# Context, weights, scales and vectors laid out turned ahead of the launch

### What does this kernel compute?

```python
x = x + mlstm(ln(x), ctx, ctx, igate, fgate)      # 8 heads; gates from concat(x, ctx, ctx) @ kernel
x = x + moe(ln(x), gate_w, gate_b, w1, b1, w2, b2)  # 8 experts, top 2, capacity 320
x = x + attention(ln(x), ctx, Wq, bq, Wv, bv)
x = x + qlora_ffn(ln(x), qweights, scales, biases, lora_a, lora_b, gamma, beta)

# in qlora_ffn, for each of 6 linear layers
w = (q / 7.5 - 1.0) * repeat(scale, 16, axis=1)   # [out, in]
y = x @ w.T + bias + (x @ lora_a.T) @ lora_b.T
```

### What does the change do?

The host hands over the context, the quantised weights, their scales and the second factors transposed, and the bias and norm vectors as columns. The kernel loads the turned context beside the plain one, and each row of scales to 16 partitions. The loads are put in another order, the first tiles of `x` in two parts. VectorE makes the scaled weight in one operation, and adds it in a further operation to the product of the factors, which is all that TensorE computes of a weight. The turns of `x` get four accumulator banks in place of two. Some small steps at the start of VectorE's list are moved, the scaling of the weights runs two iterations later, and the first expert's weights are loaded after it. The wrapper transposes with numpy before the launch.

```diff
+            sp.dma_start(xres[:, 0:2, :], xv[:, 0:2, :]).then_inc(x_first, 16)
             for g in range(NG):
-                sp.dma_start(xres[:, g * G:(g + 1) * G, :], xv[:, g * G:(g + 1) * G, :]).then_inc(x_in[g], 16)
+                t = 2 if g == 0 else g * G
+                sp.dma_start(xres[:, t:(g + 1) * G, :], xv[:, t:(g + 1) * G, :]).then_inc(x_in[g], 16)
+                sp.dma_start(ctxT[:, :, g * GT:(g + 1) * GT], ctx_T[:, :, g * GT:(g + 1) * GT]).then_inc(ctxT_in[g], 16)
+            for g in range(NG):
                 sp.dma_start(ctx_tok[:, g * G:(g + 1) * G, :], cv[:, g * G:(g + 1) * G, :]).then_inc(ctx_in[g], 16)
...
+            sp.dma_start(cols[:, :], columns).then_inc(cols_in, 16)
...
+            sp.dma_start(lbT[:, :, :], lora_b_T.rearrange("l r d -> r l d")).then_inc(ffnw_in, 16)
...
             for l in range(NL):
-                sp.dma_start(wraw[:, l, :, :], qweights[l].rearrange("(c p) d -> p c d", p=P)).then_inc(q_in, 16)
+                sp.dma_start(wraw[:, l, :, :], qweights_T[l].rearrange("(c p) d -> p c d", p=P)).then_inc(q_in, 16)
+                for c in range(DC):
+
+                    per_chunk = P // GROUP
+                    sp.dma_start(scale_sb[:, l, c, :],
+                                 scales_T[l, c * per_chunk:(c + 1) * per_chunk, :].unsqueeze(1)
+                                 .to_broadcast([per_chunk, GROUP, D])).then_inc(q_in, 16)
...
+            sp.wait_ge(wdeq_ready, NL)
             load_w1(0)
             load_w2(0)
...
-            pool.wait_ge(q_in, 16 * NL)
-            for l in range(NL):
-                pool.tensor_scalar(wdeq[:, l, :, :], wraw[:, l, :, :], 1.0 / LEVELS, -1.0,
-                                   ALU.mult, ALU.add).then_inc(unscaled_ready, 1)
...
-            def copy_ctx(t):
-                act.wait_ge(ctx_turned, t + 1)
-                nc.scalar.copy(ctxT[:, :, t * P:(t + 1) * P],
-                               bank[2 + t % 2][:, 0:D].rearrange("p (c s) -> p c s", c=DC)).then_inc(ctx_copied, 1)
-
             def copy_xT(t):
                 act.wait_ge(x_turned, t + 1)
                 nc.scalar.copy(xnT[:, :, t * P:(t + 1) * P],
-                               bank[t % 2][:, 0:D].rearrange("p (c s) -> p c s", c=DC)).then_inc(x_copied, 1)
+                               bank[t % 4][:, 0:D].rearrange("p (c s) -> p c s", c=DC)).then_inc(x_copied, 1)
...
             def ffn_weight(l):
-                act.wait_ge(wT_done, l + 1)
-                nc.scalar.copy(wT_hi[:, l, :, :], bank[l % 2][:, :].rearrange("p (c n) -> p c n", c=DC)).then_inc(wT_copied, 1)
+                act.wait_ge(wT_summed, l + 1)
+                nc.scalar.copy(wT_hi[:, l, :, :], wdeq[:, l, :, :]).then_inc(wT_copied, 1)
...
             def dequant(l):
 
-                dve.wait_ge(unscaled_ready, l + 1)
                 if l == 0:
-                    dve.wait_ge(ffnw_in, 48)
-                w4 = wdeq[:, l, :, :].rearrange("p c (s g) -> p (c s) g", g=GROUP)
-                vec.tensor_tensor(w4, w4, scale_sb[:, l, :, :].rearrange("p c s -> p (c s)").unsqueeze(2)
-                                  .to_broadcast([P, DC * NS, GROUP]), ALU.mult).then_inc(wdeq_ready, 1)
+                    dve.wait_ge(q_in, 16 * (DC + 1) * NL)
+                vec.scalar_tensor_tensor(out=wdeq[:, l, :, :], in0=wraw[:, l, :, :], scalar=-LEVELS,
+                                         in1=scale_sb[:, l, :, :], op0=ALU.add, op1=ALU.mult).then_inc(wdeq_ready, 1)
...
+            def weight_sum(l):
+
+                dve.wait_ge(wT_done, l + 1)
+                vec.scalar_tensor_tensor(out=wdeq[:, l, :, :], in0=wdeq[:, l, :, :], scalar=1.0 / LEVELS,
+                                         in1=bank[l % 2][:, :].rearrange("p (c n) -> p c n", c=DC),
+                                         op0=ALU.mult, op1=ALU.add).then_inc(wT_summed, 1)
+
             def weight_lo(l):
 
                 dve.wait_ge(wT_copied, l + 1)
-                vec.tensor_tensor(wT_lo[:, l, :, :], bank[l % 2][:, :].rearrange("p (c n) -> p c n", c=DC),
+                vec.tensor_tensor(wT_lo[:, l, :, :], wdeq[:, l, :, :],
                                   wT_hi[:, l, :, :].bitcast(F32), ALU.subtract).then_inc(wT_lo_ready, 1)
...
-                if i < NL // 2:
-                    dequant(2 * i)
-                    dequant(2 * i + 1)
+                if 2 <= i < 2 + NL // 2:
+                    dequant(2 * i - 4)
+                    dequant(2 * i - 3)
+                if NB <= i <= NB + 1:
+                    weight_sum(i - NB)
                 if NB + 1 <= i <= NB + 2:
                     weight_lo(i - NB - 1)
+                if i == NB + 3:
+                    weight_sum(2)
                 if i == NB + 4:
                     weight_lo(2)
             vec.tensor_tensor(wtop[:, :, 1], top_v[:, :, 1], top_v[:, :, 0], ALU.subtract).then_inc(topdiff_ready, 1)
+            weight_sum(3)
+            weight_sum(4)
+            w1_second(0, 0)
             weight_lo(3)
-            w1_second(0, 0)
+            weight_sum(5)
+            w1_second(0, 1)
             weight_lo(4)
-            w1_second(0, 1)
             weight_lo(5)
...
-            def turn_ctx(t):
-                pe.wait_ge(ctx_in[t // G], 16)
-                if t >= 2:
-                    pe.wait_ge(ctx_copied, t - 1)
-                for c in range(DC):
-                    ins = turn(bank[2 + t % 2][:, c * P:(c + 1) * P], ctx_tok[:, t, c * P:(c + 1) * P])
-                ins.then_inc(ctx_turned, 1)
-
             def turn_x(t):
                 pe.wait_ge(xn_ready, t + 1)
-                if t >= 2:
-                    pe.wait_ge(x_copied, t - 1)
+                if t >= 4:
+                    pe.wait_ge(x_copied, t - 3)
                 for c in range(DC):
-                    ins = turn(bank[t % 2][:, c * P:(c + 1) * P], xn[:, t % 4, c * P:(c + 1) * P])
+                    ins = turn(bank[t % 4][:, c * P:(c + 1) * P], xn[:, t % 4, c * P:(c + 1) * P])
                 ins.then_inc(x_turned, 1)
 
...
             def weight(l):
 
-                pe.wait_ge(wdeq_ready, l + 1)
-                pe.wait_ge(lb_copied, l // 2 + 1)
+                if l == 0:
+                    pe.wait_ge(ffnw_in, 32)
                 if l < 2:
                     pe.wait_ge(exp_done, (2 * NB - 1 + l) * HU)
                 else:
-                    pe.wait_ge(wT_lo_ready, l - 1)
+                    pe.wait_ge(wT_summed, l - 1)
                 for c in range(DC):
                     at = c * D
-                    mm(bank[l % 2][:, at:at + D], la_sb[:, l, c * P:(c + 1) * P], lbT[:, l % 4, :],
-                       start=True, stop=True)
-                    for o in range(DC):
-                        ins = mm(bank[l % 2][:, at + o * P:at + (o + 1) * P], wdeq[:, l, o, c * P:(c + 1) * P],
-                                 ident[:, :], start=False, stop=(o == DC - 1), skip_group_check=True)
+                    ins = mm(bank[l % 2][:, at:at + D], la_sb[:, l, c * P:(c + 1) * P], lbT[:, l, :],
+                             start=True, stop=True)
                 ins.then_inc(wT_done, 1)
 
```

More of the change, by code:

```diff
@@ L27, with mega_kernel @@
 MASKED = -1.0e30
-def mega_kernel(nc, x, ctx, igate_kernel, igate_bias, fgate_kernel, fgate_bias, gate_w, gate_b,
-                w1, b1, w2, b2, Wq, bq, Wv, bv, qweights, scales, biases, lora_a, lora_b,
-                ln_gamma, ln_beta, out):
+def mega_kernel(nc, x, ctx, ctx_T, igate_kernel, igate_bias, fgate_kernel, fgate_bias, gate_w, gate_b,
+                w1, w2, Wq, Wv, qweights_T, scales_T, biases, lora_a, lora_b_T, columns, out):
     NB, S, D = x.shape
@@ L36, in mega_kernel @@
     E, _, FF = w1.shape
-    NL, _, _ = qweights.shape
+    NL, _, _ = qweights_T.shape
     NBLK = NL // 2
@@ L85, in mega_kernel @@
         features, weights, raw, mixed = region("features", 48), region("weights", 32), region("raw", 16), region("mixed", 16)
+        scale_sb = place("scale_sb", raw, [P, NL, DC, D])
         xnT = place("xnT", features, [P, DC, T])
@@ L105, in mega_kernel @@
         bias_row = sb("bias_row", [P, NBLK, D])
-        scale_sb = sb("scale_sb", [P, NL, DC, NS])
         la_sb = sb("la_sb", [R, NL, D])
-        lb_sb = sb("lb_sb", [P, NL, DC, R])
-        lbT = place("lbT", features + 28 * KB, [R, 4, D])
+        lbT = sb("lbT", [R, NL, D])
         B1, GA, BE, BI, BQ, BV = 0, E * FC, E * FC + NBLK * DC, E * FC + 2 * NBLK * DC, \
@@ L114, in mega_kernel @@
         NROWS = B2 + E * DC
-        rows = sb("rows", [NROWS, P])
         cols = sb("cols", [P, NROWS])
@@ L255, in mega_kernel @@
         ctx_in = [sem(f"ctx_in{g}") for g in range(NG)]
-        gk_in, rows_in, router_in, attnw_in, ffnw_in, biasrow_in = (
-            sem(n) for n in ("gk_in", "rows_in", "router_in", "attnw_in", "ffnw_in", "biasrow_in"))
+        ctxT_in = [sem(f"ctxT_in{g}") for g in range(NG)]
+        x_first = sem("x_first")
+        gk_in, cols_in, router_in, attnw_in, ffnw_in, biasrow_in = (
```

(87 more changed lines are left out.)

### What does the profiler show before the change?

The page is one execution under the profiler, slowest core; times in us unless marked ns, Lnnn a source line. Parts: engine busy times, 40 slices in busy tenths (PEclk is TensorE's granted clock), DMA queues, the critical chain, the costliest instruction groups (busy, mean ns, idle before and its releaser), DMA issues.

```text
span 473.8 us, 8359 instructions
## 1 busy us (share of the span) xinstructions
PE 416.6 (88%) x2529; PEld 345.7 (73%) x2537; DVE 354.3 (75%) x1163; ACT 285.9 (60%) x706; POOL 185.3 (39%) x195
## 2 busy tenths in 40 slices
PE   1855999999999699999999999858888889989994
PEld 1633777777765489999999999446767778869773
DVE  5727898999765456767678577068999789989985
ACT  1746988888434265567566655216666378587670
POOL 5303143877775300000000000288885376656620
PEclk9985999999977879999999999959999899999999
DMA  9994000111100215455554630132100000000014
GB/s 261 243 363 150 1 0 3 46 46 44 40 26 23 79 71 183 140 167 183 155 197 133 219 118 28 51 89 53 40 21 2 2 0 2 1 0 0 1 35 143
DMA packets 34320, 39.77 MB, mean 84 GB/s; under 512 B 7630, under 2 KB 30198, under 8 KB 34280
## 3 DMA queue, kind: packets, MB, share of 16 engines
q1 hardware_dynamic: 28952, 31.37, 21.1%
q0 software_dynamic: 3728, 7.86, 5.1%
q10 hardware_dynamic: 1600, 0.05, 0.2%
HBM read 30.89 MB, written 11.53 MB: 90 GB/s over the span
## 4 chain that ended last, share of the span: by engine, by line
PE 54%; DVE 14%; issue 12%; POOL 9%; ACT 7%; DMA 3%; DVEq 1%; SPq 0%; POOLq 0%; ACTq 0%
PE bank L1523 8%; PE bank L1609 6%; POOL gath L499 6%; PE bank L1624 6%; PE bank L1774 5%; PE bank L1775 4%; PE bank L1776 4%; PE bank L1597 4%; DVE w_lo L1158 3%; PE bank L1792 2%; PE bank L1794 2%; PE bank L1793 2%; PE bank L1686 2%; DVE yb L1407 2%; DVE xnT L1443 2%
## 5 line engine op out<-in xcount | busy, mean ns | idle before, releaser
L499 POOL DMA_INDIRECT gath<-experts_dram,dest x32 | 34.4, 1074 | 151.9 <-DMA experts_dram<-y_sb 143.9
L1624 PEld LDWEIGHTS bank<-v_aug,scratch 128*128 128x128 f32 x256 | 33.3, 191 | 14.7 <-issue 11.2
L1774 PE MATMUL bank<-xT_hi,w_hi 128*128 128x320 f32 x128 | 42.0, 328 | 2.1 <-issue 1.1
L749 ACT ACTIVATE h_ring<-bank,b_cur 128x320 f32<-128x320 f32 x64 | 33.0, 528 | 15.0 <-PE bank L1776 12.7
L464 POOL TENSOR_TENSOR small<-small,mhalf 128x8 f32<-128x8 f32 x16 | 26.7, 1667 | 37.0 <-DVE small L1053 37.0
L1775 PE MATMUL bank<-xT_lo,w_hi 128*128 128x320 f32 x128 | 40.5, 316 | 0.0
L1776 PE MATMUL bank<-xT_hi,w_lo 128*128 128x320 f32 x128 | 40.4, 316 | 0.0
L1523 PE MATMUL bank<-ident,scratch 128*128 128x128 f32 x112 | 23.9, 309 | 18.6 <-DVE scratch L1350 7.7
L1792 PE MATMUL bank<-h_hi,w_hi 128*128 128x320 f32 x128 | 40.3, 315 | 0.0
L510 POOL TENSOR_TENSOR hg_lo<-xnT,hg_hi 128x512 fp32r<-128x512 f32 x24 | 30.9, 1294 | 23.5 <-ACT hg_hi L788 23.5
L1794 PE MATMUL bank<-h_lo,w_hi 128*128 128x320 f32 x128 | 39.5, 309 | 0.0
(11 more groups left out here) (224 smaller groups left out, 1290.7 us busy)
## 6 DMA issues: line engine op xcount, KB each, us to landing
w_raw<-in_L_ffn_w SPq DMA_DIRECT2D x16, 1024.0 KB, 5.5
slots_dram<-zero_row POOLq DMA_DIRECT2D x1, 2560.0 KB, 12.9
xres<-in_x SPq DMA_DIRECT2D x4, 512.0 KB, 7.5
ctx_tok<-in_ctx SPq DMA_DIRECT2D x4, 512.0 KB, 8.4
xin<-slots_dram SPq DMA_DIRECT2D x8, 256.0 KB, 5.2
experts_dram<-y_sb SPq DMA_DIRECT2D x8, 256.0 KB, 4.8
wraw<-in_L_ffn_qweights SPq DMA_DIRECT2D x6, 256.0 KB, 9.8
out_x<-o_sb SPq DMA_DIRECT2D x3, 512.0 KB, 3.1
```

The lines of the kernel that those rows point to most:

```text
L499: pool.indirect_dma_start(out=gath[:, b % 4, k, :], out_offset=None, in_=experts_dram[:, :], in_offset=bass.IndirectOffsetOnAxis(ap=dest[: ...
L1624: ins = mm(bank[4 + b % 2][:, hh * HA:(hh + 1) * HA], cmat[:, u % 2, h, :], v_aug[:, b % 2, hh, :], start=True, stop=True)
L1774: mm(dst, w1_hi[:, c, fs], xT_hi[:, c, :], start=(c == 0), stop=False)
```

### What were the times without the change?

| | |
|---|---|
| median of 3 runs | 471.42 us (471.05 to 473.53) |
| profiled execution | 475.53 us, span 473.8 us |
| TensorE busy | 416.6 us (88%) |
| VectorE busy | 354.3 us (75%) |
| ScalarE busy | 285.9 us (60%) |
| GpSimd busy | 185.3 us (39%) |
| chain that ended last | PE 54%, DVE 14%, issue 12%, POOL 9%, ACT 7%, DMA 3% |

### What was predicted before the run?

The prediction took the kernel as successive stages, each with its own limit, TensorE in the loop and drain. Start, loop and drain summed as 471.4 - 4 + 1 - 4 = 464.5 us, as stated; range 459 to 469.5.

### What happened to the run time?

Change in run time: +1.3%.

The changed kernel is slower. In the first timing it took 480.66 us (474.76 to 483.26, 4 runs) against 472.05 us (471.05 to 473.53, 4 runs) of the kernel before: ratio 1.0132, 95% interval 1.008 to 1.0184. It is slower in both, though the second interval only just leaves out 1. The ratios are estimated from fast executions alone, without those over 1.5% above the fastest of their kernel (483.26 and 484.28 here), so they are not the quotients of the medians. In the second timing it spreads over 12 us, 6.5 without its longest execution, where the kernel before spreads over 5; the reason for the spread is also the reason for the loss.

A forecast was written before the change was run, and what follows sets the result against it.

The forecast's parts named there:

- The start: From 15.4 to 31.5 us: without the context's turns and copies, the last gates are done 4 us earlier.
- The forecast's own case against itself: Start and drain: fewer turns leave TensorE at the low clock, turns and value products take twice as long; 474 us, slower 0.06.
- the larger broadcast of scales: In the loop, part of the 474 us case: it holds VectorE; no size of its own given.
- The loop: From 46.4 to 126.4 us: TensorE's, no products lost; VectorE's scaling in fuller iterations may cost 1 us.
- The drain: From 126.4 to 153 us: TensorE's; without turned weights and factors, about 6 us of turns, counted as 4 us shorter.
- From the experts on: From the experts to the end: nothing changes.

The follow-up runs named there:

- second timing: The changed kernel, unedited, timed again beside the kernel before: 474.47 us over 10 runs against 472.55, ratio 1.0042, interval 1.0006 to 1.0078.
- the weights' part alone: The changed kernel with the context again turned by TensorE and copied by ScalarE, loads in the order of before: 472.23 us, ratio 0.999 to the kernel before.

### Why was the prediction wrong?

The forecast was 464.5 us (its terms, 471.4 - 4 + 1 - 4, give 464.4), faster by 7; the kernel took 480.7 and 474.5 us in two timings, against 472.1 and 472.6 us of the kernel before.

The main cause of the loss: without the context's turns TensorE has gaps at the start, and stays at its low rate for most or all of it. Eight gate products took 1.87 us in place of 0.99, and the start from first turn to last gate 27.16 us in place of 20.67. With 32 turns of the identity put into the gaps, and nothing else changed, it took 20.90 us, and the kernel 473.0 us within 2.5 us, no longer clear of the kernel before (ratio 1.0018, interval 0.9994 to 1.0041); with the context turned on the chip again 20.94 us, and the kernel 472.2 us. Two profiled executions of the unchanged change, one at the low rate throughout the start and one that rose at 24 us, differ by 6.0 us in span and by 5.9 us in the end of the last gate, 5.1 of them in the length of the start. In the second timing the rate rose in the execution profiled, and less was lost: the last gate ended 1.8 us later than with the context turned on the chip, of 2.2 us between the two medians (474.5 and 472.2 us).

*The start.* The forecast: half of TensorE's turns and of ScalarE's copies there were the context's, so without them the last gates are done 4 us earlier. This step failed; they were done 8.0 and 2.1 us later (39.50 and 33.64 against 31.50 us). It took durations at the high rate from a trace in which the turns I removed were what held that rate. The forecast's own case against itself, TensorE at the low clock in start and drain with 474 us, named the right mechanism, but being slower had 0.06 as its chance. That its 474 us is near the second timing's 474.5 is luck in part: it also charged the larger broadcast of scales in the loop, which took 80.07 us for 80.22, and the first timing gave 480.7. The trace before held the warning: its own turns run at half rate for the first 4 us, and those 4 us have no gap.

*The loads.* The forecast left out that `x` comes later when its second group stands behind a split first one and the turned context. The first turn came at 12.37, 11.57 and, with the gaps filled, 13.00 us in three executions against 10.83; with all of `x` first it came at 10.22 and 9.99. This is worth 1 to 3 us.

*The stretch up to the loop.* Not forecast, and a gain: 10.0 to 10.2 us in place of 12.37. GpSimd's scaling of the weights, 4.47 us, ran beside VectorE's chain before, and the negation of 512 elements took 1.09 us beside it; without it, and in the trace before once the scaling was over, 0.68. The Trainium skill's "GPSIMD Engine Reference" (section "Specifications") has the two engines share their interfaces to the on-chip memory, with contention when VectorE reads two operands from that memory or works in a mode that uses both ports. The trace agrees: these negations read two. A cast with one operand was longer beside the scaling as well, 0.64 us for 0.23; whether that is the second of these cases no run here shows.

*The loop.* The forecast: 1 us later, since VectorE's scaling moves into fuller iterations. The cost did not appear: the six new scalings take 0.68 us each, as the multiplications before, and the loop takes 80.1 us against 80.2.

*The drain.* The forecast: TensorE is its limit, so without the turned weights and factors it is 4 us shorter. This step failed too: from the loop's last key product to the first turn of an expert's rows it took 40.1 and 40.6 us in two executions, and 40.1 with the weights' part alone, against 40.3. I read TensorE's 26.17 of 26.6 busy us as a limit. Taken away, the work left gaps of 1.5 to 1.8 us in which TensorE waits for VectorE's norms, which wait for GpSimd's powers: the chain through GpSimd and VectorE was as long, and TensorE's products had filled its waits. With them gone the two value products ran slower, 5.73 and 6.67 us for 4.40 and 6.09, at a granted clock of 0.63 and 0.55 for 0.82 and 0.60: as at the start, what was left of TensorE's work ran at a lower rate. The last destinations still came 1.1 us earlier, and the last four scatters took that back: two of them took 1.59 and 2.03 us where one took 1.54 and the rest about 1. Those lie beside VectorE's subtractions and sums; that the sums lengthen them was argued from the timeline, not tried, and is open, since the last scatter of the kernel before lies beside a subtraction too and took 0.97 us.

*From the experts on.* As forecast: 309.0 and 308.6 us against 309.4.

What stays open: why the weights' part, 2.6 us shorter in the profile, is only 0.3 us shorter in the median. The ten runs with it alone have mean granted clocks of 0.939 to 0.948; the kernel before has 0.954 to 0.963 in 21 of its 25 runs and is shortest where the clock is highest. The slower value products of the drain may be where the clock is lost; no profile of a shorter execution of before shows it.

### What carries over to other kernels?

Before taking work off TensorE in a stretch with waits, ask what keeps it at the high rate there: durations read at that rate need not hold once the work is gone, and here the removal lengthened the stretch that it was to shorten. An engine that is busy throughout is not for that the limit; look at who waits for whom, as here, where products that had filled the waits of another chain shortened next to nothing when they went. When a kernel's runs spread more than those before, compare two of its own profiles: here what differed between them was the cause of both the spread and the loss.

### What did the runs show of the hardware?

TensorE stayed at half rate through 27 us of the start with products for 23.08 of them, its waits no longer than 1.34 us; the same stretch with 32 filler turns came to the high rate after some 5 us. Brought to the high rate ahead of time by 40 turns, it fell back within the stretch, rose and fell again.

Ahead of its first change the granted clock was recorded as 1.00, while pairs of turns started 0.43 us apart, and 0.22 later. The execution at the low rate up to the loop has 1.00 recorded in the stretch ahead of the loop too, where the one that had risen has 0.55; its mean clock is the higher, 0.956 against 0.944, and its time the longer. All 14 timed executions of the changed kernel fit that: the five executions over 478 us have 0.951 to 0.958, the other nine, all under 475 us, 0.943 or 0.944.

VectorE's negation of two operands of 128x512 took 1.09 us beside GpSimd's scaling and 0.68 us after it, in one trace.
